# A GRU scan and an attention layer with its feed-forward part on one chip: when the verdict on the scan's misses is asked for

### Which function is being tuned?

```python
def step(h, xt):                       # GRU, 1024 steps, state of 256
    gi = sigmoid(concat([xt, h]) @ W + W_b)
    r, u = gi[:, :units], gi[:, units:]
    c = tanh(concat([xt, r * h]) @ U + U_b)
    h_new = u * h + (1.0 - u) * c
    return (h_new, h_new)

hs = scan(step, cond_1024, x)
x = x + attention(hs)                  # 16 heads, 4 groups of keys, causal, a slope per head
x = x + ffn(cond2(x, cond_1024))       # a gate per channel, then 2 of 8 experts, rank 64
```

### What was edited?

Attention starts without the verdict. The linear passes end with the misses (`miss`) and the last states (`ends`); TensorE only waits until the history is written. The squares, the maximum and the comparison move to VectorE's tile 13 of attention (`measure`), the sum over partitions to TensorE's product ahead of the sums of unit 4, in one unused column of that unit's bank (`check`), and the copy to VectorE's normalization of unit 4 (`conclude`). `until_settled` follows attention on every engine but SyncE. If misses are counted, VectorE waits for the stores, sets all of attention's semaphores back (`clear`), the exact passes are repeated, and the whole attention program runs a second time (`redo=True`), where ScalarE issues the moves and the stores that SyncE issued the first time. The buffers that `measure` and a repetition need are kept through attention, no longer sharing memory with it. The `keep_warm` products on both sides of the check are gone.

```diff
+            recurrence, ends_set, measure, check, conclude, until_settled = gru_phase(nc, phase, ctx, ins, kept)
         with ExitStack() as phase:
-            attention = attention_phase(nc, phase, ctx, out, kept)
+            attention, clear = attention_phase(nc, phase, ctx, out, kept, ends_set, measure, check, conclude)
 ...
             attention.sync(sp)
+            sp.sem_inc(loaded, 1)
 
         @block.gpsimd
         def _(pool):
-            recurrence.pool(pool)
+            one_pass = recurrence.pool(pool)
             pool.wait_ge(loaded, 1)
             attention.pool(pool)
+            until_settled(pool, "pool", loaded, one_pass, attention.pool)
 ...
-    def until_settled(engine, name, one_pass):
+    def until_settled(engine, name, loaded, one_pass, attention, clear=None):
 
         engine.wait_ge(verdict[name], 1)
         engine.sem_inc(verdict[name], -1)
         more = engine.value_load(unsettled[0:1, 0:1], min_val=0, max_val=P)
         with engine.If(more > 0):
+            if clear is not None:
+                engine.wait_ge(loaded, 2)
+                clear(engine)
+                for other in ("pe", "act", "pool"):
+                    engine.sem_inc(verdict[other], 1)
+            else:
+                engine.wait_ge(verdict[name], 1)
+                engine.sem_inc(verdict[name], -1)
             with engine.Fori(0, 2 * CHUNKS):
                 again = engine.value_load(unsettled[0:1, 0:1], min_val=0, max_val=P)
                 with engine.If(again > 0):
@@ -401,8 +413,37 @@
                     engine.wait_ge(verdict[name], 1)
                     engine.sem_inc(verdict[name], -1)
                 engine.nop()
+            attention(engine, redo=True)
             engine.nop()
 
+
+    def measure(dve):
+
+        V, ratio = nc.vector, (SMALL / (AGREE * UP)) ** 2
+        dve.wait_ge(compared, 1)
+        dve.wait_ge(off_seen, 2)
+        V.scalar_tensor_tensor(out=miss_sq[:, 0, :, 0:CHUNKS - 1], in0=miss[:, :, 0:CHUNKS - 1], scalar=ratio, in1=miss[:, :, 0:CHUNKS - 1],
+                               op0=ALU.mult, op1=ALU.mult).then_inc(compared, 1)
+        dve.wait_ge(compared, 2)
+        V.tensor_reduce(worst[:, :], miss_sq[:, :, :, :].rearrange("p a k j -> p (a k j)"), AX.X, ALU.max).then_inc(compared, 1)
+        dve.wait_ge(compared, 3)
+        V.tensor_scalar(apart[:, :], worst[:, :], SMALL ** 2, None, ALU.is_gt).then_inc(counted, 1)
+        dve.sem_inc(compared, -3)
+
+    def check(pe, to, start):
+
+        pe.wait_ge(counted, 1)
+        pe.sem_inc(counted, -1)
+        nc.tensor.matmul(to, apart[:, :], ones[:, :], start=start, stop=True, skip_group_check=True).then_inc(verdict["dve"], 1)
+
+    def conclude(dve, of):
+
+        dve.wait_ge(verdict["dve"], 1)
+        dve.sem_inc(verdict["dve"], -1)
+        nc.vector.tensor_copy(unsettled[:, :], of).then_inc(verdict["dve"], 1)
+        dve.wait_ge(verdict["dve"], 1)
+        for name in ("pe", "act", "pool"):
+            dve.sem_inc(verdict[name], 1)
 ...
         history_from_path()
+        pool.sem_inc(off_seen, 1)
         sizes()
-        until_settled(pool, "pool", history)
+        return history
 ...
         def compare_off():
-            ratio = (SMALL / (AGREE * UP)) ** 2
             dve.wait_ge(off_kept, STEPS)
             V.tensor_tensor(miss[:, :, 0:CHUNKS - 1], off_at(STEPS)[:, :, 0:CHUNKS - 1], ahead_of[:, :, 0:CHUNKS - 1], ALU.subtract).then_inc(compared, 1)
+            V.scalar_tensor_tensor(out=ends[:, :, :], in0=off_at(STEPS), scalar=1 / UP, in1=path[:, :, STEPS, :], op0=ALU.mult, op1=ALU.add).then_inc(ends_set, 1)
             dve.wait_ge(compared, 1)
-            dve.wait_ge(off_seen, 1)
-            V.scalar_tensor_tensor(out=miss_sq[:, 0, :, 0:CHUNKS - 1], in0=miss[:, :, 0:CHUNKS - 1], scalar=ratio, in1=miss[:, :, 0:CHUNKS - 1],
-                                   op0=ALU.mult, op1=ALU.mult).then_inc(compared, 1)
-            dve.wait_ge(compared, 2)
-            V.tensor_reduce(worst[:, :], miss_sq[:, :, :, :].rearrange("p a k j -> p (a k j)"), AX.X, ALU.max).then_inc(compared, 1)
-            dve.wait_ge(compared, 3)
-            V.tensor_scalar(apart[:, :], worst[:, :], SMALL ** 2, None, ALU.is_gt).then_inc(counted, 1)
-            dve.sem_inc(compared, -3)
-            V.scalar_tensor_tensor(out=ends[:, :, :], in0=off_at(STEPS), scalar=1 / UP, in1=path[:, :, STEPS, :], op0=ALU.mult, op1=ALU.add).then_inc(ends_set, 1)
             dve.wait_ge(ends_set, 1)
 ...
         compare_off()
-        conclude()
-        until_settled(dve, "dve", again)
+        return again
 ...
-        keep_warm(8)
-        check()
-        keep_warm(8)
-        until_settled(pe, "pe", last_pass)
-
-    return Programs(run_sync, run_pool, run_act, run_dve, run_pe)
-
-
-def attention_phase(nc, ctx, sems, out, kept):
+        pe.wait_ge(off_kept, STEPS)
+        pe.wait_ge(off_seen, 1)
+        return last_pass
 ...
+    VERDICT_UNIT, MEASURE_AT = 4, 13
+    verdict_at = of_unit(VERDICT_UNIT)[0:1, P - 1:P]
 ...
+    def clear(dve):
+
+        dve.wait_ge(stored, 16 * QB)
+        tiles_done, maxima_done = len(tiles), len(maxima)
+        for signal, value in ((mine_sums, 1), (mine_set, 2), (late_split, LATE_PARTS), (mixture_split, MIXTURE_PARTS), (side_sums, len(sides)),
+                              (side_hi, parts_before[-1]), (side_lo, parts_before[-1]), (side_copied, COPIED), (side_moved, 16 * len(moved_sides)),
 ...
+                              (mixed_set, QB), (mixed_hi_set, QB), (mixed_split, QB), (out_sums, QB), (out_set, QB), (stored, 16 * QB)):
+            dve.sem_inc(signal, -value)
 ...
+        if redo:
+            store(act)
 ...
         def normalize(u):
             sums = by_block(of_unit(u))
             dve.wait_ge(probs_used, last_tile[u] + 1)
+            if not redo and u == VERDICT_UNIT:
+                conclude(dve, verdict_at)
             V.reciprocal(share[u % 2][:, :], sums[:, :, HD]).then_inc(share_set, 1)
 ...
             take(beside[t])
             if t - 1 in SIDE_AT:
                 side_low(SIDE_AT[t - 1])
+            if not redo and t == MEASURE_AT:
+                measure(dve)
             for u in units_at(t, SHARE_AT):
 ...
             pe.wait_ge(probs_split, t + 1)
-            dst, first = by_block(o_bank[g % 2][half]), first_block(t)
+            if not redo and t == last_tile[VERDICT_UNIT]:
+                check(pe, verdict_at, start=False)
 ...
         for j in range(AHEAD):
+            if not redo and j == 2:
+                pe.wait_ge(ends_set, 1)
             side(j)
```

More of the change, by code:

```diff
@@ L118, in build @@
         kept.v_hi, kept.v_lo = sb("v_hi", [P, NB, GROUPS, 2 * HD], F16), sb("v_lo", [P, NB, GROUPS, 2 * HD], F16)
+        kept.unsettled = sb("unsettled", [1, 1], I32)
+        kept.ones, kept.apart, kept.worst = sb("ones", [P, 1]), sb("apart", [P, 1]), sb("worst", [P, 1])
+        wide = [P, KT, CHUNKS]
+        kept.miss, kept.miss_sq, kept.off_sq = sb("miss", wide), sb("miss_sq", [P, 2, KT, CHUNKS]), sb("off_sq", wide)
+        kept.start, kept.h32 = sb("start", wide), [sb(f"h32_{i}", wide) for i in range(2)]
+        kept.w_hi, kept.w_lo = sb("w_hi", [P, 2 * KT, G3], F16), sb("w_lo", [P, 2 * KT, G3], F16)
+        kept.xp_hi, kept.xp_lo = sb("xp_hi", [P, GT, STEPS, CHUNKS], F16), sb("xp_lo", [P, GT, STEPS, CHUNKS], F16)
         with ExitStack() as phase:
-            recurrence = gru_phase(nc, phase, ctx, ins, kept)
+            recurrence, ends_set, measure, check, conclude, until_settled = gru_phase(nc, phase, ctx, ins, kept)
         with ExitStack() as phase:
-            attention = attention_phase(nc, phase, ctx, out, kept)
+            attention, clear = attention_phase(nc, phase, ctx, out, kept, ends_set, measure, check, conclude)
         loaded = ctx.enter_context(nc.semaphore("loaded"))
@@ L132, in _ @@
             attention.sync(sp)
+            sp.sem_inc(loaded, 1)
         @block.gpsimd
         def _(pool):
-            recurrence.pool(pool)
+            one_pass = recurrence.pool(pool)
             pool.wait_ge(loaded, 1)
             attention.pool(pool)
+            until_settled(pool, "pool", loaded, one_pass, attention.pool)
         @block.scalar
         def _(act):
-            recurrence.act(act)
+            one_pass = recurrence.act(act)
             act.wait_ge(loaded, 1)
             attention.act(act)
+            until_settled(act, "act", loaded, one_pass, attention.act)
         @block.vector
         def _(dve):
-            recurrence.dve(dve)
+            one_pass = recurrence.dve(dve)
             dve.wait_ge(loaded, 1)
             attention.dve(dve)
+            until_settled(dve, "dve", loaded, one_pass, attention.dve, clear)
         @block.tensor
         def _(pe):
-            recurrence.pe(pe)
+            one_pass = recurrence.pe(pe)
             pe.wait_ge(loaded, 1)
             attention.pe(pe)
+            until_settled(pe, "pe", loaded, one_pass, attention.pe)
 def gru_phase(nc, ctx, sems, ins, kept):
```

(80 more changed lines are left out.)

### What does the profiler show before the change?

The page is one execution under the profiler, slowest core; times in us unless marked ns, Lnnn a source line. Parts: engine busy times, 40 slices in busy tenths (PEclk is TensorE's granted clock), DMA queues, the critical chain, the costliest instruction groups (busy, mean ns, idle before and its releaser), DMA issues. The chain is left out here.

```text
span 262.2 us, 7294 instructions; the slowest of 8 cores (260.1 to 262.2 us)
## 1 busy us (share of the span) xinstructions
PE 222.0 (85%) x2891; PEld 161.1 (61%) x2891; DVE 181.7 (69%) x517; ACT 163.6 (62%) x388; POOL 104.6 (40%) x187
## 2 busy tenths in 40 slices
PE   0198999999999999989899985687897998999695
PEld 0045666666666887777677773353664565768685
DVE  4557876676547999987777774189598775772664
ACT  4556677777765768444449722064798878896331
POOL 3043000002550000875545551003489998999100
PEclk9999999999999999999999999798899999999899
DMA  5789500000000000000000000000001010000001
GB/s 114 226 241 299 152 3 0 0 2 2 1 4 0 2 1 0 2 4 2 2 2 0 2 4 9 6 20 0 23 20 43 0 24 2 2 2 4 0 4 40
DMA packets 8317, 8.30 MB, mean 32 GB/s; under 512 B 2454, under 2 KB 6614, under 8 KB 8278
## 3 DMA queue, kind: packets, MB, share of 16 engines
q1 hardware_dynamic: 7440, 6.99, 10.2%
q10 hardware_dynamic: 838, 0.79, 0.9%
HBM read 6.73 MB, written 0.26 MB: 27 GB/s over the span
## 5 line engine op out<-in xcount | busy, mean ns | idle before, releaser
L1695 POOL TENSOR_TENSOR probs_lo<-probs,probs_hi 128x512 f16<-128x512 f32 (+3 forms) x48 | 43.9, 931 | 9.7 <-ACT probs_hi L1746 9.0
L1809 DVE TENSOR_REDUCE peak<-att_bank 128x1 f32<-128x512 f32 (+3 forms) x48 | 25.6, 554 | 12.0 <-PE att_bank L1982 8.0
L1745 ACT ACTIVATE probs<-att_bank 128x512 f32<-128x512 f32 (+3 forms) x48 | 23.9, 497 | 9.2 <-PE att_bank L2013 8.1
L1746 ACT ACTIVATE probs_hi<-att_bank 128x512 f16<-128x512 f32 (+3 forms) x48 | 23.9, 498 | 0.0
L732 ACT ACTIVATE off<-gru_bank 128x128 f16<-128x128 f32 x32 | 8.9, 277 | 24.1 <-PE gru_bank L1420 21.1
L1182 PE MATMUL gru_bank<-xT_hi,w_hi 128*128 128x512 f16 x24 | 8.6, 520 | 12.3 <-DVE xT_hi L787 12.3
L1979 PE MATMUL att_bank<-k_a,q_a 67*128 67x512 f16 (+3 forms) x48 | 15.6, 337 | 3.9 <-DVE peak L1809 2.9
L2010 PE MATMUL att_bank<-q_a,k_a 97*128 97x512 f16 (+3 forms) x48 | 15.9, 331 | 2.7 <-ACT probs_hi L1746 1.4
L1031 DVE SCALAR_TENSOR_TENSOR off_rh<-gru_bank,by_r 128x128 f16<-128x128 f32 x32 | 9.3, 291 | 11.7 <-PE gru_bank L1230 11.7
L2011 PE MATMUL att_bank<-q_b,k_b 128*128 128x512 f16 (+3 forms) x48 | 15.8, 328 | 0.0
L1254 PE MATMUL gru_bank<-fine_t,w_hi 128*128 128x128 f16 x168 | 13.0, 220 | 2.9 <-DVE fine_t L938 1.5
(11 more groups left out here) (350 smaller groups left out, 763.0 us busy)
## 6 DMA issues: line engine op xcount, KB each, us to landing
xT<-in_xT SPq DMA_DIRECT2D x2, 512.0 KB, 7.7
wo_raw<-in_woT SPq DMA_DIRECT2D x2, 512.0 KB, 8.8
w_raw<-in_W ACTq DMA_DIRECT2D x1, 512.0 KB, 9.1
w_raw<-in_W SPq DMA_DIRECT2D x1, 512.0 KB, 4.9
wq_raw<-in_wqT SPq DMA_DIRECT2D x1, 512.0 KB, 6.8
w_raw<-in_w1T SPq DMA_DIRECT2D x1, 512.0 KB, 7.9
w_raw<-in_w2T SPq DMA_DIRECT2D x1, 512.0 KB, 12.1
k_b<-k_a SPq DMA_DIRECT2D x3, 128.0 KB, 2.4
```

Source lines behind the costliest of these rows:

```text
L1695: G.tensor_tensor(tile_view(probs_lo[r], t), tile_view(probs[r], t), tile_view(probs_hi[r], t), ALU.subtract).then_inc(probs_split, 1)
L1745: A(tile_view(probs[r], t), tile, ACT.Exp, scale=SCORE_SCALE)
L1746: A(tile_view(probs_hi[r], t), tile, ACT.Exp, scale=SCORE_SCALE).then_inc(probs_set, 1)
L1809: V.tensor_reduce(peak[:, c, g, qb:qb + 1], m_bank[turns.index(("max", i)) % 2][:, 0:max_width(i)], AX.X, ALU.max).then_inc(peak_done, 1)
```

### How long did it take before?

| | us |
|---|---|
| time, median of 3 runs | 265.04 (264.67 to 267.01) |
| the profiled execution, its own time | 264.0 |
| its span, slowest core | 262.2 (cores: 260.1 to 262.2) |
| TensorE busy | 222.0 (85%) |
| VectorE busy | 181.7 (69%) |
| ScalarE busy | 163.6 (62%) |
| GpSimd busy | 104.6 (40%) |

### What was predicted before the run?

One chain was taken to set the time around the change: last sum, verdict, branch, attention's first product. 265.0 - 6.3 (verdict) - 1.5 (clock) + 0.5 (measurement) + 1.0 (end) = 258.7 us, 8 times in 10 within 256.8 to 260.9.

### Faster or slower?

Run time went down by 1.2%.

The changed kernel takes 261.69 us (median of 4 runs, 260.66 to 262.40), and the kernel before 266.02 us in the same comparison (4 runs, 264.67 to 267.55): a ratio of 0.9875 with a 95% interval of 0.9826 to 0.9923. By this ratio it is faster by 1.25%; the two medians lie 1.6%, 4.3 us, apart. The time is 0.8 us above the upper end of the predicted range. Two executions of kernels shown further down (270.1 and 270.8 us, cores of one die at clocks down to 0.86 and 0.82) ran in a slower state and are counted nowhere.

A forecast was written before the change was run, and what follows sets the result against it.

The forecast's parts named there:

- The main cause of the gain: Between the linear passes' last sum and attention's first product: verdict off the chain, first product at 159.3 us, 6.3 us less.
- The products at the high clock: Attention's eight gathering products: started 0.6 us after dense work, they run in about half of 3.19 us, 1.5 us less.
- The measurement on VectorE: Inside attention on VectorE: measurement and copy delay at most 2.3 us; with three tiles in flight on TensorE, 0.5 us charged.
- The question at the end: End of the kernel: every engine reads the verdict and jumps over repeated code, outlasting the store by about 1 us.
- The missing term: Attention behind the gathering products: the predicted sum holds no charge for a falling TensorE clock.
- The rival named in the prediction: End jump stalls TensorE some 8 us, measurement costs 2.3 us, products stay at low clock: 266 us; no separate chance given.

### Why was the prediction wrong in its size?

The prediction was 258.7 us (256.8 to 260.9) and the kernel took 261.69 us. The direction was right.

**The main cause of the gain is as forecast.** Between the last sum of the linear passes and attention's first product, every engine waited for the verdict, read it and branched: 6.88 us on the slowest core before, 0.37 us after. The prediction put this gain at 6.3 us; it is 6.5 us there, and 6.7 us on a typical core. With the measurement and the question out and two of TensorE's early waits filled, the kernel took 255.44 us against 264.07 us before, so the gain of about 9 us is real and nearly all of it reaches the end when nothing is given back.

**The products at the high clock.** Predicted: 1.5 us less for the gathering products. They went from 3.19 to 1.90 us on the slowest cores, and from 3.6 to 1.9 us on most of the others; another 0.5 us came off the step from them to the first copy of keys. In all 9.1 us were gained up to the first probabilities on a typical core (8.3 us from slowest core to slowest core), where the sum had 7.8.

**The measurement on VectorE.** Predicted: 0.5 us, because TensorE has three tiles in flight. Measured: 1.3 us. The core whose clock stayed high took 65.12 us for the tiles against 63.85 us before, and without the measurement six cores took 63.85 us again. The three operations (0.92 us from the first start to the last end) stand ahead of two maxima for which TensorE's row of the next tile waits; the row waited 1.05 us for VectorE, and 0.16 us for GpSimd without the measurement. So the tiles in flight did not cover a wait for the maxima.

**The question at the end.** Predicted: 1.0 us, because reading the verdict and branching would outlast the last store. Measured: 2.0 us on average in the first profile (4.3 instead of 2.3 us from VectorE's last operation to the end of the span), 2.7 us in a second; without the question it was 2.3 us, as before. The prediction took the store's own time as given, and that is what moved most: the last store landed 3.3 us behind VectorE's last operation (mean of eight cores, 2.5 to 4.4), where it landed 1.9 us behind it before the change and again with the question left out. The end of the span then followed the landing by 1.0 us instead of 0.4. So 1.5 of the 2.0 us are a store held up while the engines ask.

The Trainium skill ("Runtime: NRT & Kernel Launch", section "Instruction fetch mechanics") says that a taken branch to a target that isn't held yet has to fetch it by DMA before execution goes on. The trace agrees so far as seven instruction transfers lie near the end with the question and one without; with the second attention left out of the body there were five, and the end came no sooner (4.2 us), so the length of the body isn't the price. The larger transfers, of 16 KB, were as many, and the store's last packet ended mostly 0.7 us behind the last of them; that they hold up the store is likely and not shown.

**The missing term: the clock within attention.** This is the step that failed. The prediction took the clock for a gain at the gathering products, let it stay at its high level behind them, as it nearly does in the kernel before, and put nothing into its sum for it. In the changed kernel seven of eight cores fell to 1.2 GHz within the tiles, for 3.4 us on two, 10.2 us on three and 17.0 us on two, and took 66.0 to 70.6 us for the tiles instead of 65.12: about 0.3 us for each microsecond at the low level. The time is that of the slowest core, so the worst of eight counts, and its span was 260.2 us where the luckiest core had 255.4. With 27 useless products in three of TensorE's waits, and nothing else changed, no core's clock fell before 237 us, all eight took 65.1 us for the tiles, and the kernel took 259.14 us instead of 261.28. Both early falls come behind sparse stretches. One (171 to 174 us) was in the kernel before too, at the same place of the program, and took the clock down on 2 of 8 cores there. The other (193 to 196 us) goes with the measurement: it came on 21 of 32 cores in four profiles with it, and on 1 of 24 in three profiles without it. On 10 of those 21 cores the clock fell when the wait that the measurement makes had lasted for 0.1 to 0.3 us only, so this wait alone hardly started it; what does is not shown.

A low stretch behind the tiles adds to this. It came on one core before the change and on six after it, and with the filling on all eight; the stage behind the tiles took 17.0 to 17.5 us with it and 16.5 without.

The Trainium skill ("TensorE: Matmul & The Clock Gate", section "A second HAM failure mode: psum-queue depth-cycling") describes short idles between groups of products that let the clock swing between its two levels. The trace agrees: the clock fell behind waits of 0.2 to 1.3 us, several of them close together, though not on every core that had them.

**How it adds up.** The prediction started from 265.0 us and the comparison has 266.0 for the kernel before, +1.0; 1.3 us more were gained up to the tiles; the measurement cost 0.8 and the end 1.0 us more than charged. That comes to 260.2 us. The remaining 1.5 us are put down to the clock, which costs more than it did before; this is an estimate, worked out as what is left. It goes well with the 2.1 us that the filling gave back. The executions of before have slow cores too (spans of 265.0 to 265.6 us at a clock of 0.961, in five of seven executions of one session and two of seven of the other), so the change of clock between the two kernels is smaller than the 4.6 us that their slowest profiled cores show in the tiles.

What stays open: why before the change only 2 of 8 profiled cores fell at the first sparse place, where 20 of 32 did in four profiles after it. The clock had been low shortly before it in the old kernel, in the pause behind the verdict. That this protected the cores is doubtful: with the pause gone and the measurement left out, again only 2 of 8 profiled cores fell there. But that kernel's other executions show lower clocks, so one profile doesn't settle it.

**The rival named in the prediction** (an end of some 8 us, the measurement in full, products at the low clock: 266 us) did not come about: none of its three parts reached its size (2.0 us more at the end on average, 1.3 us for the measurement, the products at the high clock).

### What carries over to other kernels?

A pause of all engines that is taken out comes back nearly whole, if what is moved elsewhere lands where nobody waits: look not at an engine's busy share but at which operation of the other engines stands right behind the new place. Ask of every wait that a change makes or leaves whether TensorE's clock survives it, and look at all cores for it: with eight cores the worst counts, and a few products without use in the waits can take more off the time than they cost. A question asked at the end is not free because the work is done: it runs beside the last store, and here it took 2 us, most of it because the store landed later.

### What did the runs show of the hardware?

- TensorE's low stretches were 3.4, 6.8 or 10.2 us long, and eight cores with the same program had different ones in the same execution: 0 to 17.0 us within the tiles.
- They needed no long pause. Core 7 of the changed kernel fell behind 3.4 us in which TensorE was busy for 2.36 us. With the waits filled it was busy for 2.83 us in the same stretch, and no core fell at that place.
- The same stretch didn't always bring a fall: in the kernel before, core 7 was busy for 2.39 us of it and stayed at the high level, and core 5 went through 3.4 us with 2.10 us busy in both kernels and stayed there too.
- Reading one value and branching over a body at the end of the program moved the end of the span from 2.3 us to between 4.2 and 4.95 us behind VectorE's last operation (means of eight cores), and a shorter body did not shorten it.
- A store of 128 KB that was issued just as the engines began to read and branch landed 3.3 to 3.6 us behind VectorE's last operation, against 1.9 us with no question (means of eight cores).
